# Query, key and value projections of a decoder layer as one written-out stage

### Which function is being tuned?

```python
def _L0_attn_ref(hidden_states, w_qkv, q_ln_w, q_ln_b, k_ln_w, k_ln_b, w_out):
    qkv = jnp.einsum('bsd,ed->bse', hidden_states, w_qkv)
    qkv = jnp.clip(qkv, -CLIP_QKV, CLIP_QKV)
    q, k, v = jnp.split(qkv, 3, axis=-1)
    q = _layer_norm(q, q_ln_w, q_ln_b)
    k = _layer_norm(k, k_ln_w, k_ln_b)
    ...
def fake_quant(t, axis):
    s = jnp.max(jnp.abs(t), axis=axis, keepdims=True) / QMAX
    s = jnp.maximum(s, 1e-08)
    q = jnp.clip(jnp.round(t / s), -QMAX - 1.0, QMAX) * s
    ...
x = x + _L0_attn_ref(_layernorm(x, axis=-1), L0_attn_w_qkv, ...)
...
x = x + _L0_ffn_ref(_layernorm(x, axis=-1), L0_ffn_w_gate, L0_ffn_w_up, L0_ffn_w_down)
```

### What does the change do?

The three stages become one, written out as 42 slots (tile by tile, for query, key and value in turn) with one set of buffers. There are two weight sets: the key weights are loaded and split a chunk a slot in slots 1 to 10, the value weights in slots 15 to 24. Loading and splitting now happen in place (`raw` and `rest` are the same memory). The query pass stores the transposed tile whole (`x_T`, 0.5 MB), and the other two passes load and split it again. The rest of a tile is taken on GpSimd instead of VectorE. The 30 blocks of feed-forward weights stand beside slots 3 to 39; they share one pair of `raw` buffers, rounded in place, one `whole` and one PSUM tile.

```diff
+        self.raw = [mem(f"i_raw{i}", [P, most * P], F32) for i in range(2)]
+        self.whole = mem("i_whole", [P, most, P], BF16)
+        self.result = mem("i_result", [P, most, P], BF16)
+        self.most = [mem(f"i_most{i}", [P, 3, wide], F32) for i in range(2)]
+        self.turned = psum("i_turned", [P, 2 * KC, P], BF16)
...
+    def load(self, sp, slot):
+        u = self.item(slot, -1)
         if u is not None:
+            kind, row, raw = self.of(u)
+            if u >= 2:
+                sp.wait_ge(self.whole_done, u - 1)
+            sp.dma_start(raw, kind["src"](row)).then_inc(self.loaded[u % 2], 16)
...
+            for w in range(kind["wide"]):
+                ins = act.activation(raw[:, w, :], raw[:, w, :], ACT.Identity, bias=self.round_up[:, 0:1], scale=self.most[u % 2][:, 2, w:w + 1])
+            ins.then_inc(self.round_done, 1)
...
+    def make_whole(self, dve, slot):
+        u = self.item(slot, 1)
         if u is not None:
+            kind, _, raw = self.of(u)
+            size = kind["wide"] * kind["blocks"]
+            dve.wait_ge(self.round_done, u + 1)
+            if u >= 1:
+                dve.wait_ge(self.turn_done, self.pieces_until[u - 1])
+            dve.tensor_scalar(self.whole[:, 0:size, :].rearrange("p k n -> p (k n)"), raw.rearrange("p w n -> p (w n)"), ROUND, QMAX,
+                              ALU.subtract, ALU.min).then_inc(self.whole_done, 1)
...
+def projections_block(nc, sem, x, weights, gains, shifts, xT, outs, kinds, items, consts):
+    SLOTS = 3 * TILES
+    NORMED = 2 * TILES
+    W_LOAD = [1, TILES + 1]
...
+        w_raw, w_rest = zip(*(raw_and_rest(nc, ctx, f"a_w{i}", [P, KC, D]) for i in range(2)))
+        w_high = [mem(f"a_w{i}_high", [P, KC, D], F32R) for i in range(2)]
+        splits = [WeightSplitInPlace(sem, f"a_w_{n}") for n in "qkv"]
+        for c in range(3):
+            splits[c].job(weights[c], w_high[c % 2], w_raw[c % 2], w_rest[c % 2])
+        high = [mem(f"a_x{i}_high", [P, KC, P], F32R) for i in range(2)]
+        rest = [mem(f"a_x{i}_rest", [P, KC, P], F32R) for i in range(2)]
+        xin = [mem(f"a_xin{i}", [P, D], F32) for i in range(2)]
+        whole_xT = mem("a_xT", [P, KC, P], F32)
+        result = [mem(f"a_result{i}", [P, D], F32) for i in range(2)]
...
+        def w_chunk(g):
+            for c in (1, 2):
+                if 0 <= g - W_LOAD[c - 1] < KC:
+                    return c, g - W_LOAD[c - 1]
+            return None
...
+            def load_x(g):
+                if g < TILES:
+                    sp.dma_start(xin[g % 2][:, :], x[g * P:(g + 1) * P, :]).then_inc(x_in[g % 2], 16)
+                    return
+                if g < 2 * TILES:
+                    sp.wait_ge(xT_stored, 16 * (g - TILES + 1))
+                sp.dma_start(xin[g % 2][:, :], xT[g % TILES, :, :]).then_inc(x_in[g % 2], 16)
...
+            load_x(0)
+            sp.dma_start(ident[:, :], consts["ident"]).then_inc(fixed_in, 16)
+            splits[0].load(sp, 0, 2)
+            load_x(1)
+            splits[0].load(sp, 2)
+            load_gain(0)
+            sp.dma_start(ident16[:, :], consts["ident16"]).then_inc(fixed_in, 16)
+            sp.wait_ge(turned_done, 1)
+            load_x(2)
+            for g in range(SLOTS):
+                if g + 3 < SLOTS:
+                    if g + 1 < TILES:
+                        sp.wait_ge(turned_done, g + 2)
+                    else:
+                        sp.wait_ge(rest_done, g + 2)
+                    load_x(g + 3)
+                if g + 1 < TILES:
+                    sp.wait_ge(xT_copied, g + 2)
+                    sp.dma_start(xT[g + 1, :, :], whole_xT[:, :, :].rearrange("p k n -> p (k n)")).then_inc(xT_stored, 16)
+                chunk = w_chunk(g)
+                if chunk is not None:
+                    c, k = chunk
+                    if c == 2 and k == 0:
+                        sp.wait_ge(multiplied, TILES)
+                    splits[c].load(sp, k, k + 1)
+                integers.load(sp, g)
+                if g >= 1:
+                    store(g - 1)
+                if g == TILES:
+                    load_gain(1)
+            store(SLOTS - 1)
...
+            def copy_xT(g):
+                act.wait_ge(turned_done, g + 1)
+                if g >= 1:
+                    act.wait_ge(xT_stored, 16 * g)
+                    act.wait_ge(rest_done, g)
+                act.activation(whole_xT[:, :, :], turned[:, :, :], ACT.Copy).then_inc(xT_copied, 1)
...
+            root(act, 0, 0)
+            copy_xT(0)
+            take_high(0)
+            act.dma_start(xT[0, :, :], whole_xT[:, :, :].rearrange("p k n -> p (k n)")).then_inc(xT_stored, 16)
+            root(act, 0, 1)
+            splits[0].round(act)
+            for g in range(SLOTS):
+                if 1 <= g <= NORMED:
+                    root(act, 1, g - 1)
+                if g + 1 < SLOTS:
+                    if g + 1 < TILES:
+                        copy_xT(g + 1)
+                    take_high(g + 1)
+                integers.take(act, g)
+                integers.store(act, g)
+                if g + 2 < TILES:
+                    root(act, 0, g + 2)
+                chunk = w_chunk(g - 1)
+                if chunk is not None:
+                    splits[chunk[0]].round(act, chunk[1], chunk[1] + 1)
+                integers.store_scale(act, g)
+                integers.round(act, g)
+            integers.finish(act)
...
+            def take_rest(g):
+                pool.wait_ge(high_done, g + 1)
+                if g >= 2:
+                    pool.wait_ge(multiplied, g - 1)
+                src = flat(whole_xT) if g < TILES else xin[g % 2][:, :]
+                pool.tensor_tensor(flat(rest[g % 2]), src, as32(flat(high[g % 2])), ALU.subtract).then_inc(rest_done, 1)
+            take_rest(0)
+            for g in range(SLOTS):
+                if g + 1 < SLOTS:
+                    take_rest(g + 1)
+                if 1 <= g <= NORMED:
+                    i = g - 1
+                    out = result[i % 2][:, :]
+                    pool.wait_ge(normed, i + 1)
+                    pool.wait_ge(gain_in, 32 * (i // TILES + 1))
+                    pool.tensor_tensor(out, out, gain[:, :], ALU.mult).then_inc(gained, 1)
+                    pool.wait_ge(gained, i + 1)
+                    pool.tensor_tensor(out, out, shift[:, :], ALU.add).then_inc(shifted, 1)
...
+            splits[0].rest(dve)
+            for g in range(SLOTS):
+                if g >= 1:
+                    clip(g - 1)
+                    if g <= NORMED:
+                        dve.wait_ge(clipped, g)
+                        measure(1, g - 1, result[(g - 1) % 2])
+                chunk = w_chunk(g - 2)
+                if chunk is not None:
+                    splits[chunk[0]].rest(dve, chunk[1], chunk[1] + 1)
+                if 1 <= g <= NORMED:
+                    apply(1, g - 1, result[(g - 1) % 2][:, :]).then_inc(normed, 1)
+                integers.make_whole(dve, g)
+                if g + 2 < TILES:
+                    measure_x(g + 2)
+                integers.find_scale(dve, g)
+                if g + 2 < TILES:
+                    normalise_x(g + 2)
+            clip(SLOTS - 1)
...
+            pe.wait_ge(fixed_in, 32)
+            transpose(0)
+            for g in range(SLOTS):
+                c = g // TILES
+                pe.wait_ge(rest_done, g + 1)
+                if g >= 2:
+                    pe.wait_ge(clipped, g - 1)
                 for k in range(KC):
+                    if g % TILES == 0:
+                        pe.wait_ge(splits[c].rest_done, k + 1)
                     for n in range(2):
+                        cols = slice(n * HALF, (n + 1) * HALF)
+                        ins = product(pe, acc[g % 2][:, n, :], (high[g % 2][:, k, :], rest[g % 2][:, k, :]),
+                                      (w_high[c % 2][:, k, cols], w_rest[c % 2][:, k, cols]), k == 0, k == KC - 1)
+                    if k == 1 and g + 1 < TILES:
+                        transpose(g + 1)
+                    if k in (2, 4):
+                        integers.turn(pe, g, k // 2 - 1)
+                ins.then_inc(multiplied, 1)
...
+    xT = scratch("x_T", [TILES, P, D])
...
-    beside_k = [("inner", dict(inner, items=TILES, first_item=0, start=0, looped=True))]
-    beside_v = [("inner", dict(inner, items=ROWS - TILES, first_item=TILES, start=0, looped=True)),
-                ("outer", dict(outer, items=KC, first_item=0, start=TILES - KC, looped=False))]
-    for c, (wT, gain, shift, ffn_weights) in enumerate(((wqT, q_gain, q_shift, ()), (wkT, k_gain, k_shift, beside_k), (wvT, None, None, beside_v))):
-        with phase_semaphores(nc) as sem:
-            qkv_block(nc, sem, c, x, wT, gain, shift, x_parts, qkv[c], consts, ffn_weights)
+    kinds = {"inner": inner, "outer": outer}
+    slots = [3, 5, 7, 9, 11, 13] + [TILES + t for t in range(TILES) if t not in (4, 9)] + [2 * TILES + t for t in range(TILES - 2)]
```

(165 more changed lines are left out.)

233 lines of the change are left out of this document (72 added, 161 removed).

### What did one profiled run look like?

One profiled execution on the slowest core, in us unless ns is written; L12 is line 12 of the kernel. 1 busy time (PEld: TensorE's weight loads), 2 busy tenths in 40 slices (PEclk: granted clock), 3 DMA queues, 4 the chain that ended last, 5 costly groups with the idle time before them and its releaser, 6 DMA issues. The chain is left out here.

```text
span 2625.2 us, 43388 instructions
## 1 busy us (share of the span) xinstructions
PE 2341.3 (89%) x15596; PEld 1781.9 (68%) x15596; DVE 1473.9 (56%) x3741; ACT 1141.2 (43%) x3065; POOL 782.4 (30%) x876
## 2 busy tenths in 40 slices
PE   7977886977599999996999967999999987999998
PEld 6866765765488888875888846777777763444444
DVE  5646564443455566645233237877878754555554
ACT  2102323243355556563111128888888852222221
POOL 2342331000233334330110126655555522222221
PEclk9998997989699999998999978999999998999999
DMA  5538776997644445426433365443544445111110
GB/s 193 192 144 258 230 200 239 226 236 199 188 167 148 140 147 156 144 93 222 120 109 103 94 137 136 107 129 105 154 108 110 125 164 198 41 41 56 45 41 32
DMA packets 149942, 372.59 MB, mean 142 GB/s; under 512 B 35488, under 2 KB 83360, under 8 KB 141184
## 3 DMA queue, kind: packets, MB, share of 16 engines
q1 hardware_dynamic: 134320, 337.99, 42.9%
q0 software_dynamic: 3968, 14.68, 2.6%
q10 hardware_dynamic: 11456, 17.33, 2.2%
HBM read 249.75 MB, written 120.20 MB: 141 GB/s over the span
## 5 line engine op out<-in xcount | busy, mean ns | idle before, releaser
L1545 ACT ACTIVATE x_prob<-x_prob,x_least 112x375 f32<-112x375 f32 x512 | 309.5, 606 | 82.6 <-DVE x_least L1626 79.9
L1626 DVE CUSTOM_DVE_ANT_0 x_prob<-x_score,x_hide 112x375 f32<-112x375 f32 x512 | 275.5, 544 | 93.1 <-issue 92.5
L1752 PEld LDWEIGHTS x_turned_p<-x_ident,x_prob 112*125 112x125 f32 x1536 | 245.0, 195 | 53.4 <-POOL x_prob L1608 16.0
L1752 PE MATMUL x_turned_p<-x_ident,x_prob 112*125 112x112 f32 x1536 | 255.8, 277 | 24.6 <-ACT x_xqT L1574 11.5
L771 ACT ACTIVATE s_prob<-s_biased,s_least 112x112 f32<-112x112 f32 x512 | 193.0, 378 | 156.7 <-DVE s_least L878 154.4
L836 POOL TENSOR_TENSOR s_scaled<-s_prob,s_inverse 112x448 f32<-112x448 f32 x128 | 136.6, 1067 | 315.8 <-PE s_turned_p L961 254.0
L1608 POOL TENSOR_SCALAR x_prob<-x_prob,x_inverse 112x375 f32<-112x375 f32 x384 | 222.1, 595 | 0.0
L1734 PE MATMUL x_score<-x_k,x_q 96*112 96x376 f32 x512 | 193.4, 382 | 28.0 <-DMA x_ident<-in_ident 20.9
L2029 POOL TENSOR_TENSOR f_h<-f_gated,f_upped 128x512 f32<-128x512 f32 x84 | 99.0, 1178 | 366.1 <-ACT f_gated L2011 364.7
L1606 POOL TENSOR_TENSOR x_prob<-x_prob,x_inverse 112x375 f32<-112x375 f32 x128 | 110.5, 863 | 257.4 <-DVE x_inverse L1631 257.4
L2011 ACT ACTIVATE f_gated<-f_gated,f_x_scale 128x512 f32<-128x512 f32 x84 | 57.6, 686 | 205.4 <-DVE f_gated L2060 205.4
(11 more groups left out here) (218 smaller groups left out, 6217.9 us busy)
## 6 DMA issues: line engine op xcount, KB each, us to landing
s_ctx<-in_ctxT SPq DMA_DIRECT2D x16, 1504.0 KB, 6.4
x_q<-cross_q SPq DMA_DIRECT2D x96, 224.0 KB, 5.1
x_k<-cross_kT SPq DMA_DIRECT2D x96, 188.0 KB, 3.5
x_parts<-q_x_parts SPq DMA_DIRECT2D x14, 1024.0 KB, 5.5
k_x_parts<-x_parts SPq DMA_DIRECT2D x14, 1024.0 KB, 13.9
k_inner_raw<-in_w_inner SPq DMA_DIRECT2D x14, 1024.0 KB, 9.7
v_x_parts<-x_parts SPq DMA_DIRECT2D x14, 1024.0 KB, 12.2
cross_kT<-s_k2T SPq DMA_DIRECT2D x16, 752.0 KB
```

The source lines that it names most:

```text
L1545: act.activation(tile, tile, ACT.Exp, bias=least[u % RING][:, j:j + 1], scale=-1.0, accum_out=total[u % RING][:, j:j + 1]).then_inc(exp_do ...
L1626: dve.tensor_tensor_reduce(out=prob[u % RING][:, j, :], in0=score[h % SCORES][0:S, 0:S2], in1=hide[:, :], scale=-SCALE, scalar=-NEG, op0=A ...
L1752: ins = pe.transpose(turned_p[bank][0:SC, c, 0:S], prob[u % RING][:, j, c * SC:(c + 1) * SC], ident[0:S, 0:S])
```

### What were the times without the change?

| | before |
|---|---|
| median of 3 runs | 2619.83 us |
| lowest, highest | 2611.61, 2623.32 us |
| the profiled execution: time | 2626.93 us |
| the profiled execution: span in the trace | 2625.2 us |
| mean granted TensorE clock | 0.951 |
| busy: PE, PEld | 2341.3, 1781.9 us (89%, 68%) |
| busy: DVE, ACT, POOL | 1473.9, 1141.2, 782.4 us (56%, 43%, 30%) |

### Did it help?

The edit saved 3.7% of the run time.

| | before | after |
|---|---|---|
| median | 2615.72 us (4 runs) | 2517.23 us (4 runs) |
| lowest, highest | 2610.09, 2623.32 us | 2514.59, 2527.15 us |
| ratio, 95% interval | | 0.9629 (0.9589 to 0.9668) |
| profiled execution's span | 2625.2 us | 2517.6 us |
| mean granted clock | 0.951 | 0.970 |

The account below looks back on a forecast made before the run. TensorE bounds the query pass, transfers the key and value passes. Start 33, 42 tiles of 11.7 (491) and 20 give 544; hand-over 17 puts the next stage at 561, not 680: gain 119, 2,501 us, range 2,465 to 2,550.

Parts of the forecast that it names:

- The boundaries: Between query, key and value passes: removes two stage boundaries, where TensorE did 3.6 us of work in 20.
- The spread of the blocks: The 30 weight blocks are spread over the 42 tiles, so that none is left behind the last one.
- The pace of key and value tiles: Key and value passes before: each tile waits for a 1 MB activation block landing after 13.9 us; some 15.4 us a tile.
- The start: First transpose waits for a small identity queued behind about 6 MB; products begin near 33 us, where they began at 17.9.
- the tile term: All three passes after the change: 42 tiles of 11.7 us each, 491 us in the sum.
- 20 were allowed: Allowance of 20 us for buffers free a step later (blocks rounded in place) and DMA near full in the value pass.
- the hand-over: From the last product to the next stage's start: the same 17 us as before, from 544 to 561 us.
- The strongest way to slower: Two-buffer block loop and crowded queues hold every slot at 15.4 us: a loss of 17, 2,637 us; chance of slower 0.04.

### Why was the prediction right, and where it was short?

The prediction said 2,501 us (2,465 to 2,550), faster by 119 us; measured were 2517.2 us and 98.5 us less, a ratio of 0.9629 (0.9589 to 0.9668).

**The main cause of the gain.** Two parts of equal size, by the starts of the next stage in the two traces (680.1 and 577.4 us): 61 us from holes and tail (the two holes between the passes, 19.5 and 24.2 us, are gone, and the way from the last product to the next stage is 15.1 us instead of 32.0), and 60 us from tiles that take 12.9 us on average where key and value tiles took 15.0. A later first product (11.7 us) and a longer query pass (6.4 us) are paid for it. TensorE, which waited less, was also granted more clock: the mean of the key pass was 0.93 before and 0.99 after, that of the value pass 0.92 and 0.97.

**The boundaries: right, with the cause shown in part.** The prediction counted the two stage boundaries as lost time and named nothing in them that costs it. With both weight loads put back to the start of their pass, in one stage and with no barrier, TensorE stood still for 16.3 and 18.9 us and the kernel took 2569.8 us, 31 us more than the changed kernel in its second run (2538.3, on a chip where the kernel before took 2636). So the holes stay away only because the next weights are loaded and split during the pass before. The end of the stage was no small part of the old ones, though: in the kernel before, 13.0 of the 19.5 us and 17.7 of the 24.2 us had passed before the first new weight was even asked for. One stage with early weights removes both parts; what the barrier alone cost was not measured.

**The spread of the blocks: right in kind, and worth more than the tail.** With all 30 blocks beside the key and value passes and behind them, the kernel took 39 us more than in that second run. The tail grew by 45 us and the key pass by 22, while the query pass gained 5.6 and the value pass 14. The free slots and the blocks beside the query tiles take load off the key tiles: without them key slots 18 to 28 last 13 to 17 us, as in the old kernel. Value slots with a block each, but no rows to normalise, lasted 11.9 to 12.4 us in the same run, so the blocks alone do not make a slot long; what else in the key slots does was not separated.

**The pace of key and value tiles: only part of the reason was named.** The prediction said that each tile waits for a 1 MB block of split activations asked for one tile earlier. With that load halved and nothing else changed, the old kernel became only 21 us faster (ratio 0.9921), although TensorE's waits had pointed there (24.6 us in the key pass). A loop beside it had as much to say: the weight blocks had one result buffer, and ScalarE waited 108 us in the key pass for its stores. With a second buffer alone the old kernel was 30 us faster (0.9886). With both it was 44 us faster (0.983, 0.9799 to 0.986). By these times the two loops make up most of the 60 us, though not all of it: with both edits the key and value pass still took 396.2 us together, where the changed kernel took 375.4 on the same chip, and VectorE waited 47 us for blocks in the key pass. How much of these last 21 us is the spread of the blocks and how much the longer notice for the activations was not separated.

**The start: right.** The prediction estimated that the identity queued behind 6 MB puts the first product near 33 us; it came at 29.6, since the queue moved 318 GB/s in those first 20 us. With the identity's load issued early the first product came at 17.25 us and the kernel took 12.5 us less than the changed kernel in its second run. The Trainium skill, "DMA: Bandwidth & Descriptors", section "Two DMAs through the same engine are not ordered", says that within one queue of a DMA engine descriptors start in order; the trace agrees, with a 32 KB load that lands 12.5 us after its issue.

**What failed is the tile term, 42 tiles of 11.7 us (491 us).** It was the query tile of before, with no weight block beside it (98 matmuls in 20 us would make 11.4 us for its 56; the timeline has 11.8). TensorE needs more where it turns a block: query slots without one took 11.8 us and with one 12.8, undisturbed key and value slots 10.9 us with none, 11.9 with an inner and 12.3 with an outer block, and the first slot 14.7. The query pass as measured and these lengths for the other 28 slots (3 x 10.9, 17 x 11.9, 8 x 12.3) make 505 us, 14 more than the 491. From the first product to the last it took 532.6 us, so the stalls cost 27 us where 20 were allowed. The start (3.4 us early) and the hand-over (15.1 us for 17) gave some back, and the next stage began at 577.4 us where 561 were predicted. The strongest way to slower, a loop of the block buffers that holds every slot at 15.4 us, came true in some slots only (slots 22, 23 and 33 to 40 but for 36 and 38 took 13.5 to 17.8 us). It shows at slot 23 of the changed kernel, in VectorE's, ScalarE's, GpSimd's and TensorE's timelines:

```profile
317.32 2.29 DVE L315 TENSOR_REDUCE i_most<-i_raw 128x2 f32<-128x2048 f32 x1 [5.26 <-DMA i_raw<-in_w_inner]
```

```profile
320.26 2.38 ACT L334 ACTIVATE i_raw<-i_raw,a_round_up,i_most 128x1024 f32<-128x1024 f32 x2 [8.99 <-DVE i_most L319]
322.75 0.30 ACT L506 ACTIVATE a_mvq<-a_mvq,a_eps 128x1 f32<-128x1 f32 x1
322.96 1.05 ACT L519 ACTIVATE a_x_high<-a_xin 128x1024 fp32r<-128x1024 f32 x1
```

```profile
324.08 2.85 POOL L561 TENSOR_TENSOR a_x_rest<-a_xin,a_x_high 128x1024 fp32r<-128x1024 f32 x1 [7.35 <-ACT a_x_high L519]
```

```profile
326.99 0.50 PE L138 MATMUL a_acc<-a_w_high,a_x_high 128*128 128x512 f32 x1 [2.17 <-POOL a_x_rest L561]
```

A block that lands 5.3 us late holds ScalarE, which works in order, so the activations' split behind it comes late, and TensorE waits. With half of each block's load left out the kernel took 17 us less (0.9564 against 0.9639), though such a load still landed after 17.3 us.

### What carries over to other kernels?

A wait of the bounding engine names the last loop, not the only one: before halving what it waits for, look for another engine whose waits recur once a tile at the tiles' own pace. Here the two loops were worth 21 and 30 us alone and 44 together. When work is spread beside a bound stage, cost the tile from one that has the work beside it; half a microsecond to one a tile was 14 us of this miss. Put small constants that gate the first instruction ahead of the big loads (12.5 us here).

### What did the runs show of the hardware?

GpSimd, which now takes the rest of each tile, slows VectorE where the two meet. VectorE's conversion of an inner block takes 1.22 us alone and up to 3.43 us beside GpSimd; VectorE, then GpSimd, in the changed kernel:

```profile
280.42 3.42 DVE L346 TENSOR_SCALAR i_whole<-i_raw 128x2048 bf16<-128x2048 f32 x1
```

```profile
279.85 2.90 POOL L561 TENSOR_TENSOR a_x_rest<-a_xin,a_x_high 128x1024 fp32r<-128x1024 f32 x1 [2.24 <-ACT a_x_high L519]
```

GpSimd's instruction ends at 282.75 us and VectorE's at 283.84, 1.1 us later, about what the conversion takes alone: so it seems to have stood still until GpSimd was done. Where VectorE's conversion began first, it took 1.22 us, and GpSimd's instruction 3.4 us instead of the 2.4 that it takes alone:

```profile
205.95 1.22 DVE L346 TENSOR_SCALAR i_whole<-i_raw 128x2048 bf16<-128x2048 f32 x1
```

```profile
206.02 3.40 POOL L561 TENSOR_TENSOR a_x_rest<-a_xin,a_x_high 128x1024 fp32r<-128x1024 f32 x1 [4.65 <-ACT a_x_high L519]
```

The Trainium skill, "SBUF — State Buffer", section "SBUF: two separate sides", calls the port pair of the two engines an exclusive lock that the one who starts first holds for its whole instruction. The trace agrees.

A short idle time costs TensorE more than itself. In slots 35, 37, 39 and 40 of the changed kernel the tagged waits sum to 10.0 us, but the slots are 13.7 us longer than four undisturbed ones (63.0 against 4 x 12.3), with the granted clock at 0.91 in the window around 550 us. In the kernel before it was plainer: in the first 6.4 us behind the 19.5 us hole the granted clock was 0.50, and products stood 0.43 us apart, where at a granted clock of 1.00 they stand 0.23 us apart.
